# ScalarE's function tables loaded by hand in a six-stage kernel

## The edit

```diff
--- before.py
+++ after.py
@@ -45,6 +45,7 @@
 START = 8
 DATA = 112
 NEVER = -float(1 << 100)
+ROOTS, SILUS, LOG_EXPS = "sqrt_and_others", "silu_and_others", "natural_log_exp_and_others"
 
 
 def softplus_poly():
@@ -328,8 +329,11 @@
                     act.activation(xt[:, i * BLK:(i + 1) * BLK], tr_ps[0:C, :], ACT.Copy).then_inc(xt_ready, 1)
 
                 def root(b):
+                    if b:
+                        act.preload_act_table_set(ROOTS)
                     act.wait_ge(stat, STATS * b + 12)
                     act.activation(small[:, 3:4], small[:, 2:3], ACT.Sqrt).then_inc(rooted, 1)
+                    act.preload_act_table_set(SILUS)
 
                 def scale(b):
                     act.wait_ge(stat, STATS * (b + 1))
@@ -729,6 +734,7 @@
             @block.scalar
             def _(act):
                 aown = Plain(astep)
+                act.preload_act_table_set(LOG_EXPS)
                 act.wait_ge(w_in, 16 * LOADS)
                 act.activation(wv[:, :, 29:30], wv[:, :, 29:30], ACT.Exp).then_inc(rates, 1)
                 act.wait_ge(topped, 1)
```

## The program it belongs to

```python
def _gn(v): ...                      # (v - m) / sqrt(s + eps)                  stages a and d: square root
# first block
xc = silu(conv(xi) + conv_b)         # and silu(z)                              stage a: silu
delta = softplus(dt_w @ dts + dt_b)  # log1p(exp(.)), h = exp(delta*A)*h + ...  stage b: exponential, logarithm
y = (y - mu) * rsqrt(var + 1e-05) * ln_g + ln_b                               # stage c: exp(-0.5 * log(.))
x = x + (y * silu(z)) @ Wout.T
# second block
xb = silu(conv(xBCdt) + conv_b)      # and silu(z)                              stage d: silu
dt = softplus(dts + dt_bias)         # y = ssd(xs, dt, A, B, C), exp of sums    stage e: exponential, logarithm
g = out * silu(z)
g = g * rsqrt(mean(g * g) + 1e-05) * norm_w                                   # stage f: exp(-0.5 * log(.))
x = x + g @ W_out
```

## The kernel as it stood

| | before |
|---|---|
| median of 3 runs | 3323.98 us (3323.88 to 3338.97) |
| the profiled execution: time, span | 3313.96 us, 3311.9 us |
| TensorE matmuls busy | 2759.5 us, 83% |
| VectorE busy | 2337.7 us, 71% |
| ScalarE busy | 1334.1 us, 40% |
| mean granted TensorE clock | 0.908 |
| table loads of ScalarE | 203, each 1283 ns: 260.4 us |

### Profiler output for the unedited kernel

One profiled execution on the slowest core, in us unless ns is written; L12 is line 12 of the kernel. 1 busy time (PEld: TensorE's weight loads), 2 busy tenths in 40 slices (PEclk: granted clock), 3 DMA queues, 4 the chain that ended last, 5 costly groups with the idle time before them and its releaser, 6 DMA issues. The chain is left out here.

```text
span 3311.9 us, 51316 instructions
## 1 busy us (share of the span) xinstructions
PE 2759.5 (83%) x17792; PEld 1700.7 (51%) x17792; DVE 2337.7 (71%) x3481; ACT 1334.1 (40%) x2065; POOL 717.3 (22%) x903
## 2 busy tenths in 40 slices
PE   5999949999999688289999966895797698689688
PEld 3565524444444222067667744453464455456588
DVE  5555569999999676555555547887777789787443
ACT  3444344454453277234434321231132033123598
POOL 3211100000000000111111004784422577432000
PEclk9999979999999899599999977998998899799665
DMA  3323231111110366313222248545645754644785
GB/s 87 102 84 107 70 95 50 38 38 38 46 31 19 93 182 181 77 39 99 81 84 95 80 112 196 135 110 141 145 101 136 195 107 111 163 121 100 212 253 167
DMA packets 378937, 357.92 MB, mean 108 GB/s; under 512 B 118744, under 2 KB 308144, under 8 KB 378096
## 3 DMA queue, kind: packets, MB, share of 16 engines
q1 hardware_dynamic: 319312, 318.14, 36.4%
q10 hardware_dynamic: 59392, 36.74, 4.3%
HBM read 218.15 MB, written 136.58 MB: 107 GB/s over the span
## 5 line engine op out<-in xcount | busy, mean ns | idle before, releaser
L703 PE MATMUL b_V<-b_hp,b_diag 128*128 128x512 f32 x1280 | 563.3, 597 | 16.9 <-ACT b_hp L777 16.9
L1292 PE MATMUL d_m<-d_cut,d_wide 96*128 96x512 f32 (+1 forms) x1728 | 444.1, 407 | 18.7 <-DVE d_cut L1476 18.7
L1935 ACT ACTIVATE e_Pm<-e_eps 128x384 f32<-128x384 f32 x512 | 223.3, 489 | 582.4 <-PE e_eps L1848 566.2
L703 PEld LDWEIGHTS b_V<-b_hp,b_diag 128*128 128x128 f32 x1280 | 242.3, 189 | 313.7 <-issue 291.7
L1292 PEld LDWEIGHTS d_m<-d_cut,d_wide 96*128 96x128 f32 (+1 forms) x1728 | 296.0, 177 | 111.5 <-issue 18.7
L871 DVE SCALAR_TENSOR_TENSOR b_acc<-b_hp,b_wv,b_acc 128x1024 f32<-128x1024 f32 x256 | 328.2, 1282 | 7.6
L1778 POOL TENSOR_TENSOR e_xw<-e_t,e_wst 128x384 f32<-128x384 f32 x252 | 234.5, 951 | 281.7 <-DMA e_t<-scr_tm 164.4
L264 PE MATMUL a_m<-a_cut,a_wide 96*96 96x512 f32 x1152 | 281.8, 397 | 15.3 <-DVE a_cut L448 15.3
L264 PEld LDWEIGHTS a_m<-a_cut,a_wide 96*96 96x96 f32 x1152 | 184.4, 162 | 104.1 <-issue 18.7
L1866 PE MATMUL e_inps<-e_H,e_ct 64*64 64x384 f32 x1024 | 222.0, 510 | 0.4 <-DVE e_H L2042 0.4
L2050 DVE TENSOR_TENSOR e_Wm<-e_Pm 128x384 f32<-128x384 f32 x256 | 158.0, 617 | 91.1 <-PE e_yps L1878 72.5
(11 more groups left out here) (250 smaller groups left out, 4784.0 us busy)
## 6 DMA issues: line engine op xcount, KB each, us to landing
e_t<-scr_tm SPq DMA_DIRECT2D x512, 128.0 KB, 3.1
scr_tm<-d_tok SPq DMA_DIRECT2D x32, 1036.0 KB, 4.5
e_t<-scr_tm SPq DMA_DIRECT2D x512, 48.0 KB, 2.4
scr_ys<-e_acc ACTq DMA_DIRECT2D x512, 48.0 KB, 2.3
f_y<-scr_ys SPq DMA_DIRECT2D x64, 384.0 KB, 4.2
scr_xs<-a_y SPq DMA_DIRECT2D x32, 384.0 KB, 3.0
scr_zs<-a_z SPq DMA_DIRECT2D x32, 384.0 KB, 3.5
b_xs<-scr_xs SPq DMA_DIRECT2D x48, 256.0 KB, 4.5
```

The source lines that it names most:

```text
L703: last = pe.matmul(V[i % 2][:, q * BLK:(q + 1) * BLK], diag[:, g, m, :], window(k, col, c * CROWS + q * ROWS, ROWS), start=(m == 0), stop= ...
L1292: last = pe.matmul(m_ps[v][0:cn, :], wide[e][:, dy, v, c0:c0 + cn], cut[f][n % 2][:, v, dy:dy + BROWS, :], start=(dy == 0 and (e, f) == CU ...
L1935: last = act.activation(Pm[n % 2][:, d, :], e_ps[d][:, 0:NH * W], ACT.Exp)
```

## A guess before measuring

ScalarE is busy only 40% of the span, so removed loads count only where they end a wait, up to each stage's next limit. Stages c, f, b, e: 27 + 14 + 4 + 3 = 48 us; 3323.98 - 48 = 3276 us, range 3254 to 3301.

## On the chip

Faster: a run takes 2.5% less time than it did.

| | before | after |
|---|---|---|
| median | 3323.93 us (4 runs) | 3243.53 us (4 runs) |
| ratio, 95% interval | | 0.9748 (0.9707 to 0.9788) |
| the profiled execution: time, span | 3313.96, 3311.9 us | 3240.13, 3238.0 us |
| ScalarE busy | 1334.1 us | 1105.2 us |
| mean granted TensorE clock | 0.908 | 0.923 |

The kernel became 2.5% faster.

The account below looks back on a forecast made before the run.

Parts of the forecast that it names:

- Stage f, the step that failed: Stage f: ScalarE sets the pace, with 2.57 us of reloads per 6.3 us step; next limits near, 14 us gained.
- the first stretch: Stage f, first part, ScalarE busy 92.93 of 96 us: DMA share 0.95 leaves about 5 us to gain.
- the second: Stage f, second part, ScalarE busy 100.99 of 105 us: TensorE busy 94.61 at clock 0.55 leaves 10 us.
- the 82 us in f: Stage f: the table load time the change removes there, of which the prediction counted 14 us as gain.
- Stage c: Stage c: reloads lengthen a loop by up to 2.57 us per turn; TensorE becomes the limit, 27 us, at most 32.
- Stage d: Stages a and d: each root still needs its set and each silu its own, so nothing changes.
- Stages b and e: b is VectorE's, 4 us gained; e's eight reloads lie in prologues ahead of long ScalarE waits, 3 us.
- The strongest way to be wrong: Stage c: denser work lowers TensorE's clock from 0.98 to 0.75, 172.49 us grows to 225; kernel about 3330 us.

## Review

### Why the prediction was wrong: stage f was read as closed in by limits that were none

The direction was right, and so were the two stages that gain most; the size was not. The prediction gave 48 us and a time of 3276 us; measured were 80 us and 3243.53 us (73.9 us between the two profiles). Nearly all of the miss is stage f, the part of each execution in which the second block's output is gated, normalised and projected in 32 steps.

- **Main cause of the outcome.** Two table loads of 1283 ns in each of 32 steps lay on the engine that set the pace of stage f, ScalarE. Without them the stage fell from 206.8 to 163.6 us, 43.2 us; stage c gave another 33.4, and stage d took 7.2 back. With both loads put back in stage f alone it took 205.0 us again, and the kernel 3289.79 us.
- **Stage f, the step that failed.** The prediction saw rightly that ScalarE sets the pace, and then closed the gain in by two busy shares. It took 14 us, because in the first stretch "the DMA share is 0.95, which leaves about 5 us" and in the second TensorE was busy 94.61 of 105 us at a clock of 0.55, "which leaves 10". Neither was a limit. The 0.95, at 270 GB/s over 96 us, is the mean of two unlike parts, which the trace of the kernel before keeps apart:

```profile
3104.00:3130.00 26.00, 21.73 (x104) 20.52 (x104) 12.28 (x22) 25.31 (x61) 0.00 (x0) 0.50 1.11 310
3130.00:3200.00 70.00, 58.07 (x311) 55.18 (x311) 30.95 (x66) 67.62 (x167) 0.00 (x0) 0.62 0.89 255
```

- **What the data could deliver.** In the first 26 us transfers ran ahead of the work: over the 96 us 25.9 MB were moved, which is 16.5 steps of 1536 KB (the four loads and the store of a step), while TensorE got through 413 products of 28 a step, 14.8 steps. So a share of 0.95 is not a full DMA, and the 310 GB/s at a share of 1.11 stood in the trace before the change. After it the DMA carried 291 GB/s over the stage and 308 in its middle, with a share of 1.02 to 1.07. The right sum was 1536 KB a step at about 310 GB/s, 5.1 us, against 6.3 before: 1.2 us in each of 32 steps, about 40 us, where 14 were taken. Of the 43.2 us gained, 39.0 lie between the first step's logarithm and the last one's. With the load of z, a quarter of the traffic, left out as well, the stage fell to 124.4 us, so it was the delivery of the data that limited it after the change; SyncE, which issues the loads, was not tested apart from them.
- **TensorE's busy share.** The 94.61 us that the prediction took as TensorE's need were measured at a granted clock of 0.55, and products at that clock take longer: the same 896 took 179 us in stage f before, 134 after at 0.77, and 105 at 0.97 when the load of z was left out. With both loads there and 8 of 28 products a step left out, TensorE was busy 38.87 us less and the stage took 203.0 us instead of 205.0. Its busy time and its clock went with the pace and did not set it.
- **How much of the 82 us in f counted.** With one load a step put back the stage took 164.9 us, 1.3 us more than with none; with two, 41.4 more. Without the load of z it took 124.4 us, 39.2 less than with it. So ScalarE's limit stood at 6.3 us a step, the data's at 5.1, and the gain is the distance between the two, half of the 82 us of loads.
- **Stage c, right in mechanism, a little small.** The prediction said the loads lengthen a loop through VectorE and the next load of x, and that TensorE becomes the limit: 27 us, at most 32. Measured 33.4 (221.3 to 187.9 us), with TensorE busy 177.08 us. With both loads put back there, one behind the squares and one between logarithm and exponential, the stage took 211.0 us, 23.1 more: ScalarE waited for the variance in every step behind the first of them, so that one was hidden, and the second was not. In the kernel before, the first one too lay behind that wait in 6 of the 32 steps and cost some 9.4 us more in all: from the stage's first logarithm to its last the traces have 200.3 us before the change, 190.9 with both loads put back and 170.7 after it. This last part is read from the traces and was not rebuilt. So the 2.57 us per turn were lost in 6 turns; in the other 26 only the one load of 1.28 us was on the loop, and still the step came down by about 0.9 us to what looks like TensorE's own time.
- **Stage d, missed.** "In a and d each root still needs its set and each silu its own; nothing changes." The number of loads stayed, their place did not. The silu load moved from just ahead of the next silu to right behind the root, ahead of a copy that frees a buffer for TensorE. TensorE's wait there grew from 2.05 to 3.48 us for three images, 4.3 us together, and the nine products behind it took 3.63 to 3.80 us instead of 2.35, 2.35 and 3.00. The stage lost 7.2 us (606.5 to 613.7). With the load moved back ahead of the next silu the wait was 2.05 us again and the stage took 604.9 us. The granted clock was 0.84 in the 20 us around the first of these waits, against 0.91 before the change, so TensorE ran at half its full clock, the lower of its two levels, for longer. The Trainium skill, page "TensorE: Matmul & The Clock Gate", section "What's actually happening", describes a gate that lets half the clock through until activity releases it. The trace of the change agrees in direction; but with the load moved back the products behind the second wait took 3.80 us though the wait was short, so the slower products are not shown to come from the longer wait alone.
- **Stages b and e.** Predicted 4 and 3 us, measured 2.1 and 2.2. In b that is small as was read, with VectorE busy 643.27 of 685 us before the change; in the other six profiles with the new stage b, stage c began at 1123.5 to 1126.1 us, against 1128.6 before the change and 1126.4 after it, so the gain is one of 2 to 5 us. In e nothing is shown: the same code took between 1135.6 and 1149.9 us in the six profiles in which its clock was 0.88 to 0.90, a spread several times larger than the 2.2 us.
- **The strongest way to be wrong.** A lower TensorE clock in denser stages did not come about: in c it was 0.96 before and 0.97 after, in f it rose from 0.57 to 0.77. The time of about 3330 us given for that case also left out the 7 us counted for b and e; with them it is 3323.

The Trainium skill, page "ScalarE: Activation LUTs", section "Table sets: the hidden batching unit", says that one set has both logarithm and exponential, so that the pair needs a single load; the trace agrees: stages b, c, e and f have one load each after the change, where they had 186. The same page, section "What ACT_TABLE_LOAD costs", gives about 1283 ns for the load and some 1380 ns more for a drain at a switch of sets. The first figure is that of every load here. The second does not appear: in stage f of the kernel before, whose loads change the set each time, a load began 10 ns after the logarithm's end, at 3200.20 us, and the exponential began 20 ns after the load's end. Here the measurement decides.

### What to carry to other kernels

What an engine is relieved of is worth the distance to the next limit of that stage. Work that limit out from the work of a step (bytes over the highest rate that a stretch of the trace reaches, products at the clock that they would get), not from busy shares measured while something else sets the pace, and not from the mean of a window in which a start-up burst and the steady steps are mixed. When table loads are placed by hand, the place can count as well as the number: here a load ahead of a wait of its engine was hidden, and one ahead of a copy that another engine waited for lengthened stage d by 8.8 us (613.7 against 604.9). A cost that comes twice in a step need not be worth half each: in stage f one table load a step cost 1.3 us in all and the second another 40.

### What the runs showed of the hardware

TensorE's granted clock, the mean over a stage of its two levels, rose with the pace at which it was fed, over the same 28 products a step in stage f: 0.57 at 6.3 us a step, 0.77 at 5.1, 0.97 at 3.8. With 20 products a step at 6.3 us it was 0.54. A low clock with a high busy share in a stage therefore does not say that TensorE limits it.

A DMA share of 0.95 at 270 GB/s was not full: the same kind of traffic ran at 308 GB/s with a share of 1.07, and at 310 with 1.11. While the DMA share was over 1, SyncE's issue of z's load took 0.94 to 1.75 us, where it had taken 0.37 in most steps before. Loading a set that is already there took as long as loading another, 1283 ns in each of 64 loads.
